# Moving the slot scatters of a graph kernel out of the block that places the edges

## The edit

No scatter is issued in `place_edges` any more, and its semaphore `placed` goes away. The first 42 scatters (instead of numbers 48 to 101) go beside the first normalisation, and the other 349 (instead of 289) go at the head of `scores_once`. Their number, their order, their data and the clear between each two stay as they are.

```diff
-PUT_EARLY, PUT_BEFORE = 48, 102
+PUT_BEFORE = 42
...
-def place_edges(nc, K, x_dram, table, listed):
+def place_edges(nc, K, x_dram):
...
-        placed, zeroed, gathered = c.sem("placed"), c.sem("zeroed"), c.lanes("gathered")
+        zeroed, gathered = c.sem("zeroed"), c.lanes("gathered")
...
                 K["spacing"].keep(pool)
-            for g in range(PUT_EARLY // GROUP_E):
-                pool.wait_ge(placed, g + 1)
-                put_records(pool, K, table, g * GROUP_E, (g + 1) * GROUP_E, listed)
             wait_landed(pool, gathered, NB)
...
                                               place[:, g % 2, :, 1], ALU.mult, ALU.add))
-                dve.sem_inc(placed, 1)
...
-            layer_norm_once(nc, K, h, "norm0", beside=lambda pool: put_records(pool, K, table, PUT_EARLY, PUT_BEFORE, listed))
+            layer_norm_once(nc, K, h, "norm0", beside=lambda pool: put_records(pool, K, table, 0, PUT_BEFORE, listed))
...
-        place_edges(nc, K, x_dram, table, listed)
+        place_edges(nc, K, x_dram)
```

## What the kernel has to compute

```python
edge_index = jnp.stack([src, dst])
h = jnp.maximum(_layernorm(x, axis=-1), 0.0)
x = x + _L0_gnn_ref(h, edge_index, L0_gnn_W, L0_gnn_a)          # attention, 4 heads
h = jnp.maximum(_layernorm(x, axis=-1), 0.0)
x = x + _L1_gnn_ref(h, src, dst, edge_weight)                   # hyperbolic mean
h = jnp.maximum(_layernorm(x, axis=-1), 0.0)
x = x + _L2_gnn_ref(h, edge_index, L2_gnn_W1, L2_gnn_a1, L2_gnn_W2, L2_gnn_a2)
h = jnp.maximum(_layernorm(x, axis=-1), 0.0)
x = x + _L3_gnn_ref(h, edge_index, L3_gnn_W1, L3_gnn_b1, ...)   # hypergraph convolution

# the first layer, for each head
s_src = h @ a[hd, :D]
s_dst = h @ a[hd, D:]
e = jnp.exp(jax.nn.leaky_relu(s_src[src] + s_dst[dst], ALPHA))
agg = jax.ops.segment_sum(e[:, None] * h[dst], src, num_segments=N)
h_prime = agg / jax.ops.segment_sum(e, src, num_segments=N)[:, None]
```

## Baseline

| what | us |
|---|---|
| median of 3 runs | 4261.27 (4261.18 to 4268.39) |
| the profiled execution | 4261.19 |
| its span in the profile | 4258.6 |
| PE busy | 1503.5 (35%) |
| DVE busy | 2922.2 (69%) |
| ACT busy | 1413.3 (33%) |
| POOL busy | 1967.2 (46%) |
| L1103, the 391 slot scatters | 419.8 busy, mean 1.074, 123.7 idle before them |

### Profiler output for the unedited kernel

One profiled execution on the slowest core, in us unless ns is written; L12 is line 12 of the kernel. 1 busy time (PEld: TensorE's weight loads), 2 busy tenths in 40 slices (PEclk: granted clock), 3 DMA queues, 4 the chain that ended last, 5 costly groups with the idle time before them and its releaser, 6 DMA issues. The chain is left out here.

```text
span 4258.6 us, 43791 instructions
## 1 busy us (share of the span) xinstructions
PE 1503.5 (35%) x10631; PEld 933.2 (22%) x10631; DVE 2922.2 (69%) x5610; ACT 1413.3 (33%) x3645; POOL 1967.2 (46%) x2324
## 2 busy tenths in 40 slices
PE   3270201110000000000565541322221498999988
PEld 2150101110000000000222220111111386444444
DVE  5875599984678888988887866577878677132131
ACT  1442402111366567533011212344444553010011
POOL 0047778736777760002677771677777230000000
PEclk9995555555555555555887775555555799999999
DMA  3000000005776760000233332688887275868845
GB/s 143 16 21 1 4 1 1 1 1 157 200 196 190 196 170 0 0 0 19 60 91 101 101 91 60 208 258 261 257 260 236 61 204 180 331 225 277 279 144 194
DMA packets 215402, 553.60 MB, mean 130 GB/s; under 512 B 46178, under 2 KB 112412, under 8 KB 214405
## 3 DMA queue, kind: packets, MB, share of 16 engines
q0 software_dynamic: 99984, 272.83, 23.1%
q1 hardware_dynamic: 115188, 278.18, 19.2%
HBM read 485.70 MB, written 65.20 MB: 129 GB/s over the span
## 5 line engine op out<-in xcount | busy, mean ns | idle before, releaser
L2898 PE MATMUL fourth_bank<-fourth_tile,fourth_z 128*128 128x512 f16 (+1 forms) x2800 | 559.7, 362 | 19.8 <-DVEq L3059 10.1
L2257 POOL DMA_INDIRECT heads_got<-rec,heads_slot x416 | 482.3, 1159 | 134.7 <-issue 88.4
L1778 POOL DMA_INDIRECT sum_got<-rec,sum_slot x416 | 437.7, 1052 | 132.6 <-issue 68.8
L1103 POOL DMA_INDIRECT table<-edges_record,edges_place x391 | 419.8, 1074 | 123.7 <-POOL table_pause L264 107.4
L1374 POOL DMA_INDIRECT blend_got<-rec,blend_slot x416 | 401.9, 966 | 136.1 <-issue 123.7
L1474 PE MATMUL blend_count<-blend_mov,blend_stat 128*128 x1100 | 288.7, 406 | 231.6 <-DVE blend_stat L1429 213.3
L218 PE MATMUL edges_p_key<-kept_ident,edges_key_row 128*128 128x128 f32 x4 | 1.1, 427 | 981.6 <-DVEq L176 981.6
L2898 PEld LDWEIGHTS fourth_bank<-fourth_tile,fourth_z 128*128 128x128 f16 x2800 | 261.6, 99 | 311.6 <-issue 15.0
L1864 DVE TENSOR_TENSOR first_y<-first_y,sum_got 128x516 f32 x416 | 291.9, 702 | 33.3 <-DVE sum_got L1842 12.5
L2371 DVE TENSOR_TENSOR third_a_y<-third_a_y,heads_got 128x520 f32 x416 | 289.5, 696 | 1.3 <-DVE third_a_y L2371 0.2
L1428 DVE TENSOR_SCALAR blend_mov<-built_iota_low,built_low 128x800 f16 x550 | 248.7, 452 | 56.9 <-issue 47.9
(11 more groups left out here) (678 smaller groups left out, 4441.0 us busy)
## 6 DMA issues: line engine op xcount, KB each, us to landing
fourth_tile<-cs SPq DMA_DIRECT2D x100, 800.0 KB, 4.5
fourth_tile<-ct SPq DMA_DIRECT2D x100, 800.0 KB, 4.3
ct<-blend_cst SPq DMA_DIRECT2D x20, 1000.0 KB
heads_counts<-ct SPq DMA_DIRECT2D x25, 800.0 KB
cs<-heads_flipped SPq DMA_DIRECT2D x25, 800.0 KB, 5.4
attend_cnt<-ct SPq DMA_DIRECT2D x50, 256.0 KB, 3.0
sort_low_wide<-low SPq DMA_DIRECT2D x4, 3136.0 KB, 21.8
attend_cnt<-ct SPq DMA_DIRECT2D x25, 288.0 KB, 4.0
```

The costliest lines, as they stand in the source:

```text
L1103: pool.indirect_dma_start(table, bass.IndirectOffsetOnAxis(ap=K["place"][0:lanes, t:t + 1], axis=0), K["record"][0:lanes, t, :], None).the ...
L1778: pool.indirect_dma_start(got[:, t % (HELD * PART), :], None, rec_dram, bass.IndirectOffsetOnAxis(ap=slot[:, t:t + 1], axis=0)).then_inc(g ...
L2257: pool.indirect_dma_start(got[:, buf, r, :], None, rec_dram, bass.IndirectOffsetOnAxis(ap=slot[:, t:t + 1], axis=0)).then_inc(gathered[buf ...
L2898: last = pe.matmul(bank[m][:, 0:w], z2[s % 2][:, k, part, :], tile[:, n % RING, at:at + w], start=(k == 0 and part == 0), stop=(k == NB - ...
```

## Expected

The prediction took each of three blocks to end with its last engine; -30.1 (placing) - 13.9 (first normalisation) + 15 (scores) = -29 us, or -10 at the slow pace. It forecast 4233 us, 8 in 10 between 4227 and 4244.

## Timing with the edit

Run time went down by 0.76%.

The changed kernel takes 4230.03 us (median of 4 runs, 4229.06 to 4232.7) against 4261.23 us before (median of 4 runs): a ratio of 0.9924, 95% interval 0.9907 to 0.9941, or 31.2 us less. The profiled execution took 4229.06 us.

A forecast was written before the change was run, and what follows sets the result against it.

The forecast's parts named there:

- the three terms: Predicted changes of the placing, first normalisation and scores blocks: -30.1, -13.9 and +15 us.
- Placing, forecast -30.1 us: Placing block: without the 48 scatters' tail VectorE (331.20 us) ends it instead of GpSimd (361.30), about 30.1 us less.
- Normalisation, forecast -13.9 us: First normalisation: 42 scatters fit beside VectorE's work, so it ends with VectorE (446.81), not GpSimd (460.73): 13.9 us less.
- Scores, forecast +15 us: Scores: sixty more scatters at 1.37 us take 82 us against 68.0 us of GpSimd idle; record scatters start 15 us later.
- the low pace: Scores: 1.37 us per added scatter with its clear, 15 us later; the slow alternative was 1.70 us, 34 us later.
- Later stages shift as a whole: After the scores: later stages do the same work and only move in time, with no term in the sum.
- The way to the other side: Placing held to 361 us by something else, keeping its 30 us; scores at slow pace: about 4281 us; chance of slower 0.02.

## Afterwards

### Why the prediction came out

The forecast was 4233 us (4227 to 4244) and a gain; measured were 4230.03 us and a ratio of 0.9924 (0.9907 to 0.9941). The direction and all three places were right. The sizes of the three terms were each off by 4.5 to 8 us: the two blocks gave 9.8 us more than forecast and the scores cost 8.0 more, while two differences that were not forecast (-4.1 and +3.2) nearly cancelled too. That the total came out within 3 us was luck.

- **Main cause of the 31.2 us.** Two blocks ended on GpSimd, which was still issuing scatters after VectorE had finished. The scatters moved to a block where GpSimd had idled 68.0 us waiting for VectorE. The placing gave 35.4 us and the normalisation 18.4 us; the scores, where 60 more scatters did not fit entirely, took back 23.0 us less 4.1. A kernel with no scatter in the placing, but with 410 small clears on GpSimd instead, spent 118.4 us from the placing's begin to the next block, against 87.7 in the changed one and 123.1 before: it is GpSimd's time that held the block, for all but 4.7 of the 35.4 us.
- **Placing, forecast -30.1 us, measured -35.4.** The step that failed took the gain as the gap between the two engines' last instructions (331.20 and 361.30). The block's end costs more behind GpSimd than behind VectorE: 6.5 us from GpSimd's last clear to VectorE's next instruction before, 0.53 us from VectorE's last instruction in the changed kernel.
- **Normalisation, forecast -13.9 us, measured -18.4.** The same step. That 42 scatters end before VectorE was right (407.25 and 410.74). With this part of the change alone the normalisation was 18.7 us shorter by the trace, and the kernel took 0.9952 (0.9936 to 0.9969) of its time before.
- **Scores, forecast +15 us, measured +23.0.** The pace was mis-sized. 289 scatters took 422.6 us before (471.26 to 893.91) and 349 took 513.1 (416.83 to 929.98), so the 60 added cost 90.5 us, 1.51 each, not 1.37. The argument that VectorE's single long run makes the low pace likelier had it the wrong way round: most of the 60 ran beside VectorE's chain of sums, at 74/49 = 1.51 us, and a pace of 1.37 holds only where VectorE is idle or works otherwise. That the excess counts in full was right: with 325 scatters in the scores instead of 349 the first record scatter came 492.3 us after the block's begin instead of 514.6, and with 24 left in the placing, where GpSimd then ends 2.8 us ahead of VectorE, that kernel took 4210.65 us, a ratio of 0.9863 (0.9847 to 0.988).
- **Not foreseen: the end of the scores.** From the first record scatter to the next layer it is 38.6 us instead of 42.7. In the traces in which GpSimd had waited 49 or 68 us for the records it is 43 us, in those in which it had waited 12 us or not at all 37 to 39 us. The record scatters themselves take 31.6 us both before and after; the difference is GpSimd's wait behind the last of them, 7.04 instead of 11.12 us. The cause is open.
- **"Later stages shift as a whole"** holds only roughly: from the next layer's begin to the end it was 3253.6 us before and 3256.8 after, and 3249.0 to 3261.4 over the traces of kernels that are equal there. The 3.2 us given back lie inside that spread.
- **The way to the other side**, that something other than the scatters holds the placing block to 361 us, fell: without the scatters the next block began at 331.80.

### What to carry to other kernels

Where blocks end with a barrier, look in each for the engine that ends last: work that nobody waits for is free in a block as long as it ends before that block's last engine, and costs its full length behind it. When such work is moved, price it at the pace that it has beside the work of the new place, and find where the covered part stops: here 325 scatters were free in the scores and 349 cost 23 us. And compare not only the ends of the engines, but the time from there to the next block's first instruction.

### What the runs showed of the hardware

- An indirect DMA on GpSimd is slowed by what VectorE does beside it. The timeline of the changed kernel, GpSimd first and then VectorE in the same stretch: beside VectorE's additions and subtractions of two SBUF tiles every second scatter takes 1.31 instead of 0.97 us; beside VectorE's memset (925.30 to 936.11) all take 0.92 to 0.98 us.

```profile
894.93 1.31 POOL L1103 DMA_INDIRECT table<-edges_record,edges_place  x1 [0.28 <-POOL table_pause L264]
896.23 0.12 POOL L264 MEMSET table_pause<- 128x4 f32 x1
896.63 0.97 POOL L1103 DMA_INDIRECT table<-edges_record,edges_place  x1 [0.28 <-POOL table_pause L264]
```

```profile
894.81 0.57 DVE L405 TENSOR_TENSOR once_u<-once_s,once_t 128x400 f32<-128x400 f32 x1
895.42 0.58 DVE L406 TENSOR_TENSOR once_u<-first_y,once_u 128x400 f32<-128x400 f32 x1
896.03 0.57 DVE L407 TENSOR_TENSOR once_t<-once_acc,once_t 128x400 f32<-128x400 f32 x1
```

  From 830 to 900 us neither TensorE nor ScalarE has an instruction. Where VectorE's products take one operand from SBUF and the other from PSUM (`once_part`), the scatters take 0.97 to 0.98 us as well. First VectorE, then GpSimd:

```profile
905.78 14.69 DVE L764 TENSOR_TENSOR once_rows<-scored_h,once_part 128x2560 f32<-128x2560 f32 x5
```

```profile
911.15 0.97 POOL L1103 DMA_INDIRECT table<-edges_record,edges_place  x1 [0.28 <-POOL table_pause L264]
...
912.51 0.97 POOL L1103 DMA_INDIRECT table<-edges_record,edges_place  x1 [0.28 <-POOL table_pause L264]
...
913.88 0.98 POOL L1103 DMA_INDIRECT table<-edges_record,edges_place  x1 [0.28 <-POOL table_pause L264]
```

  The Trainium skill, SBUF — State Buffer, section "Who interferes with whom", says that a VectorE instruction with two SBUF inputs contends with a GpSimd instruction that reads SBUF; the 1.31 against 0.97 us agree with that, as far as a scatter that reads its places and records from SBUF is such an instruction. No run changed VectorE's operands alone; the stretch with one operand in PSUM differs from the chain in shape and operation too.

- The end of a block takes longer behind GpSimd than behind VectorE: 0.53 us behind VectorE, 2.6 us behind GpSimd's clears, 4.5 and 6.5 us behind 24 and 48 scatters. It is not the same behind every scatter: in the changed normalisation the next block's DMA was issued at 411.22, 0.48 us after VectorE and only 4.0 us after GpSimd's last clear, where before it was issued 4.9 us after that clear. The view of the DMA queues of the kernel before from 361.5 to 368 us shows 32 packets of the scatters' queue and none of the queues that load instructions; from 362.1 to 367.8 no engine has a counted instruction and the DMA share is 0.00, so the scatters' traffic does not fill the tail either:

```profile
DMA packets 32, 0.00 MB, mean 0 GB/s; under 512 B 32, under 2 KB 32, under 8 KB 32
...
q0 software_dynamic: 32, 0.00, 0.4%
```

  The Trainium skill, Runtime: NRT & Kernel Launch, section "Instruction fetch mechanics", says that a taken branch out of the loaded pages forces a DMA fetch; these rows show none in the tail, so they don't bear it out as the cause here. What the tail consists of is open.
